# Mixture-of-experts layer: the combining stage is replaced by accumulating indirect transfers into the output

**Profiler page.** How to read it: one execution, slowest core, us unless ns; L and a number is a source line. 1 busy time by engine, 2 the same in 40 slices (tenths; PEclk the granted TensorE clock), 3 DMA queues, 4 the chain that set the end, 5 groups by cost and what they waited for, 6 DMA issues and landing times. The chain is left out here.

```text
span 1283.7 us, 26925 instructions
## 1 busy us (share of the span) xinstructions
PE 967.4 (75%) x5997; PEld 794.0 (62%) x6016; DVE 834.5 (65%) x1684; ACT 692.1 (54%) x1196; POOL 552.8 (43%) x559
## 2 busy tenths in 40 slices
PE   5986989388888876750799999989899899985000
PEld 5986889134444435540688888878788788874000
DVE  6996998388888856654635646455646656562754
ACT  4996989577787753221634645455646555551000
POOL 3798998244444434674212222222222122220776
PEclk9998999699999985555799999999999899998555
DMA  6355331300000001113953647273555655552777
GB/s 217 127 181 172 117 118 34 131 1 1 0 0 0 0 1 58 49 34 97 277 166 116 204 131 226 87 236 123 182 177 155 197 180 171 173 172 90 211 236 207
DMA packets 112181, 162.18 MB, mean 126 GB/s; under 512 B 13984, under 2 KB 63520, under 8 KB 112000
## 3 DMA queue, kind: packets, MB, share of 16 engines
q1 hardware_dynamic: 86960, 102.53, 25.6%
q0 software_dynamic: 13648, 38.06, 10.6%
q10 hardware_dynamic: 11520, 20.98, 4.4%
HBM read 127.67 MB, written 33.85 MB: 126 GB/s over the span
## 5 line engine op out<-in xcount | busy, mean ns | idle before, releaser
L1421 POOL COPY e_index<-s_list 128x1 uint32 x81 | 29.9, 369 | 365.3 <-PE ps_rows_T L1445 358.2
L792 POOL TENSOR_TENSOR hidden_ln<-hidden,s_ln 128x512 f32<-128x512 f32 x64 | 89.9, 1406 | 130.6 <-DVE hidden L840 130.6
L1424 POOL DMA_INDIRECT e_rows<-rows,e_index x81 | 94.2, 1163 | 71.5 <-POOL e_index L1421 71.5
L1579 DVE TENSOR_TENSOR e_rows_T_low<-ps_rows_T,e_rows_T_high 128x512 fp32r<-128x512 f32 x81 | 55.7, 688 | 100.5 <-ACT e_rows_T_high L1526 96.7
L1454 PE MATMUL ps_e_gate<-e_gate_up_high,e_rows_T_high 128*128 x320 | 113.8, 356 | 0.0
L1548 ACT ACTIVATE e_out<-ps_e_out 128x512 f32<-128x512 f32 x80 | 47.2, 590 | 107.2 <-PE ps_e_out L1459 107.2
L1454 PE MATMUL ps_e_up<-e_gate_up_high,e_rows_T_high 128*128 x320 | 99.6, 311 | 0.9 <-DVE e_gate_up_low L1571 0.7
L1455 PE MATMUL ps_e_gate<-e_gate_up_low,e_rows_T_high 128*128 x320 | 100.0, 313 | 0.0
L1456 PE MATMUL ps_e_gate<-e_gate_up_high,e_rows_T_low 128*128 x320 | 99.6, 311 | 0.0
L1571 DVE TENSOR_TENSOR e_gate_up_low<-e_stage_gate_up,e_gate_up_high (+1 forms) x64 | 61.3, 957 | 58.4 <-ACT e_gate_up_high L1520 57.3
L1456 PE MATMUL ps_e_up<-e_gate_up_high,e_rows_T_low 128*128 x320 | 99.1, 310 | 0.0
(11 more groups left out here) (225 smaller groups left out, 3195.8 us busy)
## 6 DMA issues: line engine op xcount, KB each, us to landing
results<-e_out ACTq DMA_DIRECT2D x80, 256.0 KB
e_stage_gate_up<-in_L_ffn_Wg SPq DMA_DIRECT2D x32, 384.0 KB, 5.4
e_stage_gate_up<-in_L_ffn_Wu SPq DMA_DIRECT2D x32, 384.0 KB, 6.1
s_x<-in_gate_T SPq DMA_DIRECT2D x16, 512.0 KB, 5.4
s_x<-in_up_T SPq DMA_DIRECT2D x16, 512.0 KB, 5.1
s_x<-in_down_T SPq DMA_DIRECT2D x16, 512.0 KB, 5.1
e_stage_down<-in_L_ffn_Wd SPq DMA_DIRECT2D x32, 256.0 KB, 3.9
e_stage_down<-in_L_ffn_Wd SPq DMA_DIRECT2D x64, 128.0 KB, 4.2
```

Of the source, the lines that this page charges most:

```text
L792: nc.gpsimd.tensor_tensor(hp[:, par, n * 512:(n + 1) * 512], h[:, n % 2, :], S["ln"][:, n * 512:(n + 1) * 512], ALU.mult).then_inc(hp_done, 1)
L1424: nc.gpsimd.indirect_dma_start(x[:, par, :], None, S["rows"], bass.IndirectOffsetOnAxis(idx[:, par:par + 1], 0), bounds_check=TOKENS - 1). ...
L1579: nc.vector.tensor_tensor(xl[:, par, :], ps_x[:], xh[:, par, :].bitcast(F32), ALU.subtract).then_inc(xl_done, 1)
```

**Old kernel.**

- device time, median of 3: 1283.98 us (1283.52 to 1284.22)
- profiled execution: its own time, span: 1285.41 us, 1283.7 us
- granted TensorE clock, mean: 0.882
- busy: PE, DVE, ACT, POOL: 967.4, 834.5, 692.1, 552.8 us
- chain that ended last, by engine: POOL 3%, issue 3%, DMA 1%
- DMA: 162.18 MB, mean 126 GB/s

**Computes.**

```python
def _routing(x2d, gate_w):
    logits = x2d @ gate_w.T
    rw = softmax(logits); scores = sigmoid(logits)
    _, sel = top_k(scores, 4)
    w = take_along_axis(rw, sel); w = w / w.sum(axis=-1, keepdims=True)
    return w, sel
def _moe(x2d, Wg, Wu, Wd, cw):
    g = einsum('th,ehi->eti', x2d, Wg); u = einsum('th,ehi->eti', x2d, Wu)
    a = silu(g) * u * cw.T[:, :, None]
    return einsum('eti,eih->th', a, Wd)
x = x + (_moe(h, Wg, Wu, Wd, cw_large) + 0.05 * _moe(h, cWg, cWu, cWd, cw_small))   # h = cond(x)
```

**Modification.** The routing weights become 32 further columns of `rows` (one for each expert, zero where not chosen). VectorE multiplies the hidden values by the tile's weight column as it forms them, in instructions that it had before. `bitnet` stores x in the output. For every tile, GpSimd adds the tile's 128 weighted result rows to the output's rows with an indirect transfer that accumulates. Tiles of one expert hit different tokens, so an add waits for the three before it only if its tile is its expert's first; otherwise it waits for the fourth before it. Places of a list that hold no token point at 128 spare rows behind the output. The buffers of gathered rows and of results become four deep and lie in `s_x`; gathers run three tiles ahead. `combine`, `results`, the zero fill of its unused tiles and `slot` go.

```diff
@@ bitnet
+            sp.dma_start(S["rows"][TOKENS:TOKENS + P, :], S["zrow"][:].bitcast(F32)).then_inc(S["x_stored"], 16)
+            for i in range(TILES):
+                sp.wait_ge(x_done, done(i + 1))
+                sp.dma_start(S["out"][i * P:(i + 1) * P, :], S["x"][:, i, :]).then_inc(S["x_stored"], 16)
@@ route, sync
+            sp.wait_ge(weighed, 1)
+            sp.dma_start(S["rows"][0:TOKENS, C:ROW].rearrange("(n p) e -> p n e", p=P), weight[:]).then_inc(weight_out, 16)
             sp.wait_ge(listed, 16)
+            sp.wait_ge(weight_out, 16)
@@ route, gpsimd
+            nc.gpsimd.iota(S["list"][:], pattern=[[0, E * JT + 1]], base=TOKENS, channel_multiplier=1).then_inc(blank, 1)
@@ route, vector
+            v.tensor_scalar(tab[:, 3:4], within[:], 0.0, 16.0, ALU.is_equal, ALU.mult)
...
+            dve.wait_ge(exp_done, 1)
+            then(v.tensor_tensor(weight[:], exps[:], chosen[:], ALU.mult))
+            then(v.tensor_reduce(total[:], weight[:], AX.X, ALU.add))
+            then(v.reciprocal(rtotal[:], total[:]))
+            v.tensor_tensor(weight[:], weight[:], rtotal[:].unsqueeze(2).to_broadcast([P, TILES, E]), ALU.mult).then_inc(weighed, 1)
...
-            for i in range(TILES):
-                last = v.tensor_tensor(hot2[:, i, :, :], hot[:, i, :, :], base[:].unsqueeze(1).to_broadcast([P, K, E]), ALU.mult)
-            then(last)
-            then(v.tensor_reduce(slotf[:], hot2[:], AX.X, ALU.add))
...
@@ experts, gpsimd
+            for n in range(XS):
+                nc.gpsimd.dma_start(S["out"][TOKENS + n * (P // XS):TOKENS + (n + 1) * (P // XS), :],
+                                    S["zrow"][n * (P // XS):(n + 1) * (P // XS), 0:C].bitcast(F32)).then_inc(added[n], 16)
...
+            def add(four, n):
+                t = four * XS + n
+                c = look(pool, S["tile_col"], t, 0, E * JT)
+                new_expert = look(pool, S["tile_first"], t, 0, 16)
+                pool.wait_ge(added[n], four * 16 + 16)
+                nc.gpsimd.tensor_copy(to[:, n:n + 1], S["list"][:, bass.ds(c, 1)]).then_inc(targeted, 1)
+                pool.wait_ge(targeted, done(t + 1))
+                pool.wait_ge(y_done, done(t + 1))
+                for back in range(1, XS):
+                    if not isinstance(four, int) or four or n >= back:
+                        pool.wait_ge(added[(n - back) % XS], (four + (n - back) // XS) * 16 + 16 + new_expert)
+                pool.sem_inc(target_ready, 1)
+                nc.gpsimd.indirect_dma_start(S["out"], bass.IndirectOffsetOnAxis(to[:, n:n + 1], 0), y[:, n, :], None,
+                                             bounds_check=TOKENS + P - 1, oob_is_err=True,
+                                             compute_op=ALU.add).then_inc(added[n], 16)
...
+            with pool.Fori(1, E // XS) as four:
+                for n in range(XS):
+                    gather(four * XS + n + XS - 1, (n + XS - 1) % XS)
+                    add(four, n)
@@ experts, scalar
-                    act.wait_ge(stored[1 - par], tt * 16 + par * 16)
-                    nc.scalar.activation(y[:, 1 - par, :], ps_y[1 - par][:], ACT.Copy).then_inc(y_done, 1)
-                    act.wait_ge(y_done, done(t))
-                    act.dma_start(S["results"][bass.ds((t - 1) * P, P), :], y[:, 1 - par, :]).then_inc(stored[1 - par], 16)
+                    act.wait_ge(added[(n - 1) % XS], (four + (n - 1) // XS) * 16 + 16)
+                    nc.scalar.activation(y[:, (n - 1) % XS, :], ps_y[1 - par][:], ACT.Copy).then_inc(y_done, 1)
@@ experts, vector
+                    w = x[:, n, bass.ds(C + look(dve, S["tile_expert"], t, 0, E - 1), 1)]
...
-                    nc.vector.tensor_tensor(a[:, par, 0:2 * P], ps_u[par][:, 0:2 * P], sg[:, par, 0:2 * P], ALU.mult)
+                    nc.vector.scalar_tensor_tensor(out=a[:, par, 0:2 * P], in0=ps_u[par][:, 0:2 * P], scalar=w,
+                                                   in1=sg[:, par, 0:2 * P], op0=ALU.mult, op1=ALU.mult)
@@ program
-        combine(nc, A, S, out)
```

More of the change, by code:

```diff
@@ L47 @@
 WIDE = LARGE + SMALL
+ROW = C + E
 SMALL_SCALE = 0.05
@@ L198, in mix @@
         dmax, guess, rden = (S["x"][:, spare + 2 * k:spare + 2 * k + 2, :] for k in range(3))
-        rem = S["list"][:].bitcast(F32)
+        rem = S["list"][:, 0:T].bitcast(F32)
         corr = S["logits"][:].rearrange("p i e -> p (i e)")
@@ L918, in route @@
         expert = sb("expert", [P, 2, K], F32)
-        hot = sb("one_hot", [P, TILES, K, E], F32)
-        hot2 = sb("one_hot_times", [P, TILES, K, E], F32)
-        chosen = sb("chosen", [P, 2, E], F32)
+        hot = sb("one_hot", [P, 2, K, E], F32)
+        hot2 = sb("one_hot_times", [P, 2, K, E], F32)
+        chosen = sb("chosen", [P, TILES, E], F32)
         before = sb("before", [P, 2, E], F32)
-        rank = sb("rank", [P, TILES, K], I32)
+        rank = sb("rank", [P, 2, K], I32)
         high = sb("rank_high", [P, 2, K], I32)
@@ L927, in route @@
         token = [sb(f"token_of{i}", [P, 1], U32) for i in range(2)]
-        slotf = sb("slot_f", [P, TILES, K], F32)
+        total = sb("chosen_sum", [P, TILES], F32)
+        rtotal = sb("chosen_rsum", [P, TILES], F32)
+        exps = sb("logit_exp", [P, TILES, E], F32)
+        weight = sb("expert_weight", [P, TILES, E], F32)
         lmax = sb("logit_max", [P, TILES], F32)
@@ L963, in route @@
         placed = sem("r_placed")
+        blank = sem("r_list_blank")
         zeroed = sem("r_lists_zeroed")
@@ L971, in route @@
         shift = sem("r_shift")
+        exp_done = sem("r_exp")
+        weighed = sem("r_weighed")
+        weight_out = sem("r_weight_out")
         tabled = sem("r_tabled")
@@ L996, in _ @@
                 sp.sem_inc(s, 16)
-            sp.dma_start(S["lists"].rearrange("(p a) b -> p (a b)", p=P), S["zrow"][:]).then_inc(zeroed, 16)
+            sp.wait_ge(blank, 1)
+            sp.dma_start(S["lists"].rearrange("(p a) b -> p (a b)", p=P), S["list"][:, 0:E * JT]).then_inc(zeroed, 16)
             def step(i, par, ii):
                 sp.wait_ge(mixed, done(i + 1))
-                sp.dma_start(S["rows"][bass.ds(i * P, P), :], o[:, par, :]).then_inc(stored[par], 16)
+                sp.dma_start(S["rows"][bass.ds(i * P, P), 0:C], o[:, par, :]).then_inc(stored[par], 16)
             with sp.Fori(0, TILES // 2) as ii:
@@ L1007, in _ @@
                 sp.wait_ge(s, 64 * (TILES // 2))
-            sp.dma_start(S["list"][:], S["lists"].rearrange("(p a) b -> p (a b)", p=P)).then_inc(listed, 16)
+            sp.dma_start(S["list"][:, 0:E * JT], S["lists"].rearrange("(p a) b -> p (a b)", p=P)).then_inc(listed, 16)
             for s in stored:
                 sp.wait_ge(s, 16 + 16 * (TILES // 2))
+            sp.wait_ge(weighed, 1)
+            sp.dma_start(S["rows"][0:TOKENS, C:ROW].rearrange("(n p) e -> p n e", p=P), weight[:]).then_inc(weight_out, 16)
             sp.wait_ge(listed, 16)
+            sp.wait_ge(weight_out, 16)
         @block.gpsimd
@@ L1109, in _ @@
             pe.wait_ge(tabled, 1)
-            for k in range(3):
+            for k in range(4):
                 last = nc.tensor.transpose(ps_tab[0:1, k * P:(k + 1) * P], tab[:, k:k + 1], S["ident"][:])
@@ L1143, in link @@
                         dve.sem_inc(passing, 1)
[L1145 removed]
+                here = hot[:, par, :, :]
                 times = hot2[:, par, :, :]
[L1147 removed]
+                ranks = rank[:, par, :]
                 dve.wait_ge(scored, done(i + 1))
@@ L1155, in step @@
                                      expert[:, par, :].unsqueeze(2).to_broadcast([P, K, E]), ALU.is_equal), bare=False)
-                v.tensor_reduce(chosen[:, par, :], here.rearrange("p k e -> p e k"), AX.X, ALU.add).then_inc(routed, 1)
+                v.tensor_reduce(col(chosen, i), here.rearrange("p k e -> p e k"), AX.X, ALU.add).then_inc(routed, 1)
                 dve.wait_ge(ranked, done(i))
                 dve.wait_ge(routed, done(i + 1))
-                v.scalar_tensor_tensor(out=before[:, 1 - par, :], in0=chosen[:, par, :], scalar=float(RANK),
+                v.scalar_tensor_tensor(out=before[:, 1 - par, :], in0=col(chosen, i), scalar=float(RANK),
                                        in1=before[:, par, :], op0=ALU.mult, op1=ALU.add)
@@ L1188, in then @@
                 dve.wait_ge(seq, count[0])
+            then(v.tensor_reduce(lmax[:], S["logits"][:], AX.X, ALU.max))
+            v.tensor_tensor(shifted[:], S["logits"][:], lmax[:].unsqueeze(2).to_broadcast([P, TILES, E]), ALU.subtract).then_inc(shift, 1)
             v.memset(onesr[:], 1.0)
@@ L1197, in _ @@
             then(v.tensor_tensor_scan(cum[:], onesr[:], ntf[:], 0.0, ALU.mult, ALU.add))
-            v.tensor_tensor(base[:], cum[:], ntf[:], ALU.subtract)
             then(v.tensor_scalar(passed[:], cum[:], tile[:, 0:1], None, ALU.is_le))
-            v.tensor_reduce(tab[:, 0:1], passed[:], AX.X, ALU.add)
+            v.tensor_reduce(past[:], passed[:], AX.X, ALU.add)
```

(190 more changed lines are left out.)

23 lines of the change are left out of this document (12 added, 11 removed).

**Forecast.** It took TensorE and its partners to pace the experts' stage and 64 indirect gathers the unoverlapped combining stage. Sum: 1284.0 - 101.0 + 7.5 + 3 + 1 = 1194.5 us; predicted 1194 us, range 1185 to 1214.

**Outcome.** Slower: a run takes 4.0% more time than it did.

The changed kernel takes 1335.63 us (median of 4 runs, 1334.49 to 1339.79) against 1284.1 us before: ratio 1.0404, 95% interval 1.0379 to 1.0430, slower. The forecast was 1194 us.

A forecast was written before the change was run, and what follows sets the result against it.

The forecast's parts named there:

- Removing the combining stage: After the experts' last result: the 101.0 us of combining go, and a 7.5 us tail for the last add replaces them.
- Routing and first fills: Before the first gather: 3 us for the weights' transfer behind the list's, 1 us for four fills GpSimd issues.
- GpSimd's load: Experts' stage: GpSimd's work per tile doubles to 4.5 of 7.3 us; four buffers hide a first tile's wait; no cost.
- The experts' other costs: Experts' stage: ScalarE loses a store's issue, VectorE gains a register load for each tile; zero net.
- The rival given for a slower time: Experts' stage: accumulating transfers landing in, say, 22 us pace the 32 first tiles, 122 us more, about 1315 us; chance 0.03.

**Why the prediction was wrong.**

The main cause of the slowdown is an order of issue on GpSimd. Each gather of input rows stands behind an add that waits for a result, and that result comes only one TensorE step (6.2 us for a short one) before the rows are needed, while the result's copy, the add's issue, index copy, gather and landing take 8.3 us. TensorE waited 117.0 us for late gathers, 43 times, beside the opening wait of 24 us that the kernel before has too. With the gather of tile t+4 issued ahead of the add of tile t, and nothing else changed, the kernel took 1199.4 us instead of 1335.6, and only the opening wait was left. How late a gather is depends on the transfer behind which it stands: with plain stores in place of the adds, in the slow order, the kernel took 1260.8 us.

- **Removing the combining stage.** Forecast: 101.0 us fall away and a tail of 7.5 us stands in their place. The tail was 10.1 us. Right in mechanism. It was 1.1 us until the last add was issued (forecast 0.5), 4.9 us from the start of the issue to the landing (forecast 1.0 + 6), and 4.1 us from there to the end of the span, for which the forecast had no term. Over all adds the landing is a median of 5.1 us, below the estimated 6, and the traces count it from the start of the issue, so the forecast's 1.0 us of issue was counted twice.
- **Routing and first fills.** Forecast 4 us more until the first gather, measured 2.2 us. Near enough, though the two parts were not measured apart.
- **GpSimd's load: the step that failed.** The prediction reckoned that a copy, a wait and an issue, twice, are 4.5 of 7.3 us, and that four buffers hide the adds' waits. That is a sum of busy time, and the sum was not even far off. But an engine that is half idle can still be late: what counts is when, in its fixed order, an instruction gets its turn. The overlap of gathers and TensorE's work, taken for granted, is what failed: 117.0 us of waiting where the forecast had none. "Three tiles ahead" counts against the add that follows. The gather of tile t+3 also stands behind the add of tile t-1, whose result comes at the end of step t, and its rows are turned at the start of step t+2, so one step of lead was left. The question to put was: behind which wait does each gather stand, and how long before its use does that wait end? The trace before had the terms: copy of the result (0.60 us), an issue (1.0 us), index copy and wait (0.18 + 0.98 us) and landing (4.2 us). With the forecast's own 0.5 us until GpSimd sees a result they make 7.5 us, over the 6.6 us that the median step from one result to the next took in the kernel before.
- **The experts' other costs, taken as zero net.** With the gathers ahead the stage took 589.8 us against 582.4 before, so 7.4 us. With plain stores as well it took 574.8 us (one execution), less than before, with VectorE's weighted product and register load still in it. So these cost nothing that shows, and the small miss goes to the adds, as far as one execution shows. With the order mended the rest of the sum holds: 1199.4 us against the forecast 1194.
- **The rival given for a slower time.** It said that landings of 22 us would pace the stage at each expert's first tile. It named about 1315 us. The landings were 5.1 us in the median (8.3 at most), and with that wait taken out, the adds still accumulating, the kernel was only 7.3 us faster (1328.3 us). The direction of the rival came true by a mechanism it did not name.
- **The clock.** It was in no term. With 43 waits in the stage TensorE's granted clock fell from 0.99 to 0.90 on average, and TensorE was busy for 1015.3 us, against 969.8 us for the same matmuls with the gathers ahead: 45.5 us on top of 117.0 us of waiting. With plain stores it was 981.1 us, 11.3 on top of 78.0. The Trainium skill (TensorE: Matmul & The Clock Gate, Part 1) has the throttled clock as the default that activity releases; the trace agrees, with 1.2 GHz granted for 3 us behind a wait of 2.08 us and 2.4 GHz in the next step, which had no wait, so a wait of TensorE costs more than its length.

Why the add could not simply go to another engine's queue: the Trainium skill (DMA: Bandwidth & Descriptors, SWDGE vs HWDGE vs iDMA) says that accumulating during a transfer is open to transfers issued from GpSimd only. No run here tried another engine.

Open: with the gather first, plain stores instead of adds gave a further 11.5 us (1187.9 against 1199.4 us, a single time; the wait at a first tile was out too), and which part of the adds costs that was not isolated.

**What to carry to other kernels.**

When a transfer that depends on results is put into the queue of an engine that also prefetches, write the engine's order down and count the lead of each prefetch from the end of the last wait ahead of it, not in buffers. Put the prefetch whose buffer is free ahead of the wait on the result: here the swap of two calls was worth 136 us of 1336. And for a wait of TensorE that recurs, add what the clock loses: here about two fifths of the wait (45.5 us for 117.0), and a seventh where the waits were shorter (11.3 us for 78.0).

**What the runs showed of the hardware.**

- An accumulating indirect transfer of 128 rows of 2 KB held GpSimd for a median of 1638 ns, a plain indirect store of the same rows 1058 ns. The add landed in 5.1 us from the start of its issue, against 4.2 us for a gather in the kernel before.
- The one-column copy that GpSimd runs right behind an accumulating issue took 709 ns, behind a plain one 194 ns. In the timeline it starts before the issue's record ends (852.87 against 851.77 + 1.60), so part of the copy may be the issue's rest.
- The stall fell unevenly: 43 waits in 80 tiles. In the first 32 tiles, where gathers and adds alternate, a late step hides the next gather; after them it is the order, two gathers and then two adds, that gives only the first of each pair too little lead.
- TensorE's granted clock was at its lower level, 0.51 of 2.4 GHz, for the 3 us after a wait of 2.08 us, and at 1.00 in the next step, from 849.77 to 856 us, which had no wait.
